# A graph-attention layer and a routed 16-expert layer on one core: shared down product two steps behind, the self score as a matmul, all expert slots filled at the start

## What was changed

The shared expert's down product, its addition and the store of its group move from lag -1 to lag -2. The order of the parts is new on PE, ACT and DVE. The self part of the score is added on PE by a matmul of the identity with the broadcast self column; ACT makes one copy of the four score tiles, scaled by 0.2, and DVE takes the maximum of that copy and the scores in PSUM. In the second stage the ring is filled at once: six weight loads are issued behind the first five tiles and the last group's store, and a later expert is loaded into the slot of the one just finished, five tiles behind. A new row of the table holds the count of loads that a tile's expert waits for; for experts 2 to 7 it is that of all eight slots.

```diff
-PREFETCH = 3
+PREFETCH = RING - 1
+BEHIND = 5
...
-            stages(sp, (2, expert_weights), (-1, store_group))
+            stages(sp, (2, expert_weights), (-2, store_group))
...
             def next_expert(m):
                 first = sp.value_load(table[0:1, 2, bass.ds(m, 1)], min_val=0, max_val=1)
-                done = m - PREFETCH if isinstance(m, int) else sp.to_reg(m - PREFETCH)
                 with sp.If(first == 1):
...
-                    if not (isinstance(m, int) and m <= PREFETCH):
-                        sp.wait_ge(s_const, 16 * CONSTS)
-                        sp.wait_ge(s_dn, done)
+                    sp.wait_ge(s_dn, m)
...
-            stages(sp, (-1, store_group), groups=late_groups)
-            for e in range(KEPT, PREFETCH):
+            stages(sp, (-2, store_group), groups=first_late)
+            stages(sp, (-2, store_group), groups=second_late)
+            for e in range(KEPT, RING):
                 sp.dma_start(ring[:, e].bitcast(F32), split_w[e - KEPT]).then_inc(s_w, 16)
...
                 if listed(j, AHEAD):
                     load_tile(j + AHEAD, (u + AHEAD) % 8)
-                if listed(j, 0):
-                    next_expert(j)
+                if listed(j, -BEHIND):
+                    next_expert(j - BEHIND)
...
                 act.wait_ge(s_nb, b + 1)
-                for j in range(GS):
-                    last = nc.scalar.activation(att[:, j], p_n[:, j * P:(j + 1) * P], ACT.Identity,
-                                                bias=hsb[:, p, j, O:O + 1])
-                last.then_inc(s_slope, 1)
+                nc.scalar.activation(att[:].rearrange("p j n -> p (j n)"), p_n[:], ACT.Copy, scale=SLOPE).then_inc(s_slope, 1)
...
-            stages(act, (0, copy_x2T), (-1, shared_silu), (3, norm1), (0, exp_logits), (2, exp_scores), (3, copy_xnT),
-                   (4, guess), (1, guess_last), (2, split_next), (-1, high0), (2, copy_probT), (-1, high1), (3, copy_h),
-                   (1, norm2), (0, rows_high), (3, split_shared), (3, slope), by_four=(norm2,))
+            stages(act, (2, slope), (0, copy_x2T), (2, exp_scores), (2, split_next), (0, exp_logits), (-1, shared_silu),
+                   (3, copy_xnT), (4, guess), (1, guess_last), (2, copy_probT), (0, rows_high), (1, norm2), (-1, high0),
+                   (-1, high1), (3, copy_h), (4, norm1), (3, split_shared), by_four=(norm2,))
...
-                nc.vector.scalar_tensor_tensor(att[:], att[:], SLOPE, att[:], ALU.mult, ALU.max).then_inc(s_att[0], 1)
+                nc.vector.tensor_tensor(att[:], att[:], p_n[:].rearrange("p (j n) -> p j n", j=GS),
+                                        ALU.max).then_inc(s_att[0], 1)
...
-            stages(dve, (1, add_graph0), (2, attention0), (1, add_graph1), (2, attention1), (1, add_graph2), (4, stats1_0),
-                   (1, add_graph3), (-1, gated0), (4, stats1_1), (0, route0), (4, deviation), (1, deviation_last),
-                   (0, route1), (-1, gated1), (0, route2), (0, route3), (4, newton0), (1, newton0_last), (0, route4),
+            stages(dve, (1, add_graph0), (1, add_graph1), (2, attention0), (2, attention1), (-2, sum0), (4, stats1_0),
+                   (-2, sum1), (1, add_graph2), (4, stats1_1), (1, add_graph3), (4, deviation), (1, deviation_last),
+                   (0, route0), (0, route1), (0, route2), (0, route3), (4, newton0), (1, newton0_last), (0, route4),
                    (4, newton1), (1, newton1_last), (0, route6), (4, newton2), (1, newton2_last), (0, route7),
-                   (4, newton3), (1, newton3_last), (-1, low0), (0, route8), (0, route9), (0, route10), (-1, low1),
-                   (2, split_next), (3, split_shared), (-1, sum0), (0, route11), (-1, sum1), (0, rows_low), (0, positions0),
-                   (0, route12), (0, positions1), (0, positions2), by_four=(stats1_0, route10, route12, positions2))
+                   (4, newton3), (1, newton3_last), (0, route8), (-1, gated0), (0, route9), (0, route10), (-1, gated1),
+                   (2, split_next), (0, route11), (0, route12), (3, split_shared), (-1, low0), (-1, low1),
+                   (0, rows_low), (0, positions0), (0, positions1), (0, positions2),
+                   by_four=(stats1_0, route10, route12, positions2))
...
                 dve.reg_load(experts[u % 4], table[0:1, 0, bass.ds(j + 0, 1)])
-                e = dve.value_load(table[0:1, 0, bass.ds(j + 0, 1)], min_val=0, max_val=E - 1)
-                dve.wait_ge(s_w, 16 * (e + 1))
+                loaded = dve.value_load(table[0:1, 5, bass.ds(j + 0, 1)], min_val=16 * KEPT, max_val=16 * E)
+                dve.wait_ge(s_w, loaded)
...
                 for j in range(GS):
                     dst = p_n[:, j * P:(j + 1) * P]
-                    last = nc.tensor.matmul(dst, hsb[:, p, j, O + 1:O + 2].to_broadcast([P, P]), ident,
+                    nc.tensor.matmul(dst, hsb[:, p, j, O + 1:O + 2].to_broadcast([P, P]), ident, start=False, stop=False)
+                    last = nc.tensor.matmul(dst, ident, hsb[:, p, j, O:O + 1].to_broadcast([P, P]),
                                             start=False, stop=j == GS - 1)
...
-            stages(pe, (0, transpose_x2), (-1, shared_gate), (0, logits), (-1, shared_up), (3, transpose_xn1),
-                   (2, transpose_prob), (3, project), (2, attend), (-1, shared_down), (0, ranks), (3, score_sums),
+            stages(pe, (0, transpose_x2), (-2, shared_down), (0, logits), (-1, shared_gate), (3, transpose_xn1),
+                   (2, transpose_prob), (-1, shared_up), (3, project), (2, attend), (0, ranks), (3, score_sums),
                    by_four=(transpose_x2,))
```

More of the change, by code:

```diff
@@ L55 @@
 EARLY = 4
-VALUES = 5
+VALUES = 6
 AHEAD = 5
@@ L62 @@
 EARLY_STORES = GROUPS - 4
-LATE = 1
 KEPT = 2
-PREFETCH = 3
+PREFETCH = RING - 1
+BEHIND = 5
 C_ID, C_LOW = 0, P
@@ L204, in build @@
         ej = sb("ej", [P, 8, 2], F32)
+        ej2 = sb("ej2", [P, 3, 2], F32)
         tv = sb("tv", [P, VALUES, 2], F32)
@@ L352, in each_group, with first_late, second_late @@
                 body(n, n % 4, n // 4)
-        def late_groups(eng, body):
-            for n in range(GROUPS, GROUPS + LATE):
-                body(n, n % 4, n // 4)
+        def first_late(eng, body):
+            body(GROUPS, 0, GROUPS // 4)
+        def second_late(eng, body):
+            body(GROUPS + 1, 1, GROUPS // 4)
         def ahead(n, u, r, lag):
@@ L507, in step_b @@
                     load_tile(j + AHEAD, (u + AHEAD) % 8)
-                if listed(j, 0):
-                    next_expert(j)
+                if listed(j, -BEHIND):
+                    next_expert(j - BEHIND)
             each_tile(sp, step_b)
+            for m in range(SLOTS + DRAIN - BEHIND, SLOTS):
+                next_expert(m)
             for i in range(BUFS):
@@ L707, in _ @@
             high0, high1 = gated_high(0), gated_high(1)
-            stages(act, (0, copy_x2T), (-1, shared_silu), (3, norm1), (0, exp_logits), (2, exp_scores), (3, copy_xnT),
-                   (4, guess), (1, guess_last), (2, split_next), (-1, high0), (2, copy_probT), (-1, high1), (3, copy_h),
-                   (1, norm2), (0, rows_high), (3, split_shared), (3, slope), by_four=(norm2,))
-            stages(act, (-1, shared_silu), (-1, high0), (-1, high1), groups=late_groups)
+            stages(act, (2, slope), (0, copy_x2T), (2, exp_scores), (2, split_next), (0, exp_logits), (-1, shared_silu),
+                   (3, copy_xnT), (4, guess), (1, guess_last), (2, copy_probT), (0, rows_high), (1, norm2), (-1, high0),
+                   (-1, high1), (3, copy_h), (4, norm1), (3, split_shared), by_four=(norm2,))
+            stages(act, (-1, shared_silu), (-1, high0), (-1, high1), groups=first_late)
             act.wait_ge(s_counted, 1)
@@ L1026, in _ @@
             nc.vector.tensor_scalar(ej[:, 6], ej[:, 0], float(E - 1 - PREFETCH), None, ALU.is_le)
+            nc.vector.tensor_scalar(ej[:, 7], ej[:, 0], 1.0, None, ALU.is_ge)
+            nc.vector.tensor_scalar(tv[:, 5], ej[:, 0], float(KEPT), float(16 * RING), ALU.is_ge, ALU.mult)
+            nc.vector.tensor_scalar(ej2[:, 0], ej[:, 0], 1.0, 16.0, ALU.add, ALU.mult)
             nc.vector.tensor_scalar(tv[:, 0], ej[:, 0], float(E - 1), None, ALU.min).then_inc(s_tb, 1)
@@ L1030, in _ @@
             nc.vector.tensor_copy(tv[:, 4], ej[:, 3])
-            nc.vector.tensor_tensor(tv[:, 2], ej[:, 3], ej[:, 6], ALU.mult).then_inc(s_tb, 1)
+            nc.vector.tensor_tensor(ej2[:, 2], ej[:, 7], ej[:, 6], ALU.mult)
+            nc.vector.tensor_tensor(ej2[:, 1], ej2[:, 0], tv[:, 5], ALU.max).then_inc(s_tb, 1)
             dve.wait_ge(s_tb, 10)
+            nc.vector.tensor_tensor(tv[:, 2], ej2[:, 2], ej[:, 3], ALU.mult)
+            nc.vector.tensor_scalar(tv[:, 5], ej2[:, 1], float(16 * KEPT), float(16 * E), ALU.max, ALU.min)
             nc.vector.tensor_scalar(tv[:, 1], ej[:, 5], float(E * REGION), None, ALU.min).then_inc(s_tb, 1)
```

(11 more changed lines are left out.)

## The program it belongs to

```python
def gnn(X, A, W, a):
    h = einsum('bnf,fo->bno', X, W)
    att_self = einsum('bno,od->bnd', h, a[0])
    att_neigh = einsum('bno,od->bnd', h, a[1])
    e = leaky_relu(att_self + swapaxes(att_neigh, 1, 2), 0.2)
    e = e + -1e9 * (1.0 - A)[None]
    alpha = softmax(e, axis=-1)
    return concatenate([einsum('bij,bjo->bio', alpha, h), h], axis=-1)

def ffn(x, ...):                       # 8192 tokens, 16 experts, top 3
    shared_out = swiglu(x @ shared_gate_up.T) @ shared_down.T
    affinity = sigmoid(x @ gate_w.T)
    _, sel = top_k(affinity + expert_bias, 3)
    gating = normalised affinity of the three
    routed_out = sum over the three of gating * expert(x)
    return shared_out + routed_out

x = x + gnn(layernorm(x), adj, ...)
x = x + ffn(layernorm(x), ...)
```

## The kernel as it stood

| what | value |
|---|---|
| timed runs, median | 996.52 us |
| the profiled execution, its own time | 992.49 us |
| its span in the profile | 990.4 us |
| PE busy | 854.4 us (86%) |
| VectorE (DVE) busy | 590.2 us (60%) |
| ScalarE (ACT) busy | 561.5 us (57%) |
| GpSimd (POOL) busy | 560.1 us (57%) |
| mean granted TensorE clock | 0.95 |

### One profiled run, no edit

How to read it: one execution, slowest core, us unless ns; L and a number is a source line. 1 busy time by engine, 2 the same in 40 slices (tenths; PEclk the granted TensorE clock), 3 DMA queues, 4 the chain that set the end, 5 groups by cost and what they waited for, 6 DMA issues and landing times.

```text
span 990.4 us, 25326 instructions
## 1 busy us (share of the span) xinstructions
PE 854.4 (86%) x5295; PEld 741.9 (75%) x5296; DVE 590.2 (60%) x1909; ACT 561.5 (57%) x1449; POOL 560.1 (57%) x445
## 2 busy tenths in 40 slices
PE   1688888878888866589999999999999989879994
PEld 1577777767777755478888888888888867768883
DVE  2588879868888755245555555555555544335552
ACT  2798978877887641235555555555555544425552
POOL 3127776774776665346656656666665545526564
PEclk9989999998999887699999999999999998989997
DMA  8466676654556335766666677766666887877573
GB/s 276 171 222 230 231 257 224 240 210 170 205 203 218 125 112 168 203 152 107 104 107 107 104 164 120 161 108 106 104 109 106 198 224 168 206 245 115 97 107 41
DMA packets 90253, 161.47 MB, mean 163 GB/s; under 512 B 11872, under 2 KB 76000, under 8 KB 86624
## 3 DMA queue, kind: packets, MB, share of 16 engines
q0 software_dynamic: 41728, 63.04, 34.4%
q1 hardware_dynamic: 47616, 97.09, 30.7%
q10 hardware_dynamic: 864, 0.84, 0.4%
HBM read 73.51 MB, written 87.41 MB: 162 GB/s over the span
## 4 chain that ended last, share of the span: by engine, by line
PE 57%; DMA 14%; DVE 9%; ACT 8%; issue 7%; SPq 3%; POOL 1%; POOLq 0%; DVEq 0%; ACTq 0%
PE bank L1187 16%; PE bank L1188 15%; PE bank L1189 15%; DMA ring<-split_w 6%; PE bank L1243 4%; PE bank L1273 4%; DMA ring<-in_weights 3%; DVE sxl L951 2%; DVE shl L963 2%; DMA xl<-lists 2%; ACT ring L629 1%; ACT ring L637 1%; PE bank L1161 1%; DMA out<-ysb,dest 1%; POOL lists L536 1%
## 5 line engine op out<-in xcount | busy, mean ns | idle before, releaser
L570 POOL DMA_INDIRECT out<-ysb,dest x208 | 323.6, 1556 | 257.4 <-ACT ysb L735 183.2
L536 POOL DMA_INDIRECT lists<-ring,pos x192 | 200.8, 1046 | 125.7 <-DVE pos L945 66.4
L1059 DVE TENSOR_TENSOR xTl<-bank,xTh 128x256 fp32r<-128x256 f32 x208 | 88.4, 425 | 195.1 <-ACT xTh L719 173.5
L724 ACT ACTIVATE hTh<-bank 128x256 fp32r<-128x256 f32 x208 | 79.8, 384 | 215.2 <-PE bank L1273 214.3
L1187 PE MATMUL bank<-ring,xTh 128*128 x416 | 187.1, 450 | 5.4 <-DVE xTl L1059 4.6
L1188 PE MATMUL bank<-ring,xTh 128*128 x416 | 168.2, 404 | 0.0
L1189 PE MATMUL bank<-ring,xTl 128*128 x416 | 167.9, 404 | 0.0
L1065 DVE TENSOR_TENSOR hTl<-bank,hTh 128x256 fp32r<-128x256 f32 x208 | 88.4, 425 | 85.7 <-ACT hTh L724 85.2
L1187 PE MATMUL bank<-ring,hTh 128*128 x416 | 135.0, 325 | 0.3 <-DVE hTl L1065 0.3
L719 ACT ACTIVATE xTh<-bank 128x256 fp32r<-128x256 f32 x208 | 79.9, 384 | 90.4 <-PE bank L1243 90.3
L1189 PE MATMUL bank<-ring,hTl 128*128 x416 | 117.5, 283 | 0.0
(11 more groups left out here) (148 smaller groups left out, 1694.3 us busy)
## 6 DMA issues: line engine op xcount, KB each, us to landing
xl<-lists SPq DMA_DIRECT2D x208, 136.5 KB, 2.1
split_w<-ring SPq DMA_DIRECT2D x14, 1536.0 KB, 5.9
ring<-split_w SPq DMA_DIRECT2D x14, 1536.0 KB, 6.6
ring<-in_weights SPq DMA_DIRECT2D x17, 768.0 KB, 7.9
X<-in_x POOLq DMA_DIRECT2D x16, 512.0 KB, 7.6
out<-X SPq DMA_DIRECT2D x16, 512.0 KB, 6.0
out<-ysb,dest POOLq DMA_INDIRECT x208, 3.9
lists<-ring,pos POOLq DMA_INDIRECT x192
```

What stands on the lines that cost most here:

```text
L536: nc.gpsimd.indirect_dma_start(out=lists, out_offset=bass.IndirectOffsetOnAxis(ap=pos[p][:, i:i + 1], axis=0), in_=x2[p][:, j, :], in_offs ...
L570: nc.gpsimd.indirect_dma_start(out=rows, out_offset=bass.IndirectOffsetOnAxis(ap=dest[u][:, 0:1], axis=0), in_=ysb[u][:], in_offset=None, ...
L724: nc.scalar.activation(hTh[:, u % 2].rearrange("p k t -> p (k t)"), p_hT[u % 2][:, 0:FF], ACT.Copy).then_inc(s_hh, 1)
L1059: nc.vector.tensor_tensor(xTl[:, u % 2].rearrange("p k t -> p (k t)"), p_xT[u % 2][:, 0:D], xTh[:, u % 2].rearrange("p k t -> p (k t)").bi ...
```

## A guess before measuring

The prediction took a round of waits between engines to set the first stage's step, and PE to bound the second stage. 26 us gained less 5 us lost made 21 us gained: 976 us, expected between 958 and 995 us.

## Measured

Slower: a run takes 3.9% more time than it did.

The changed kernel takes 1030.8 us (median of four runs) beside 993.4 us for the kernel before: a ratio of 1.039, with a 95% interval of 1.033 to 1.046. The change makes the kernel 4% slower.

The account below looks back on a forecast made before the run.

Parts of the forecast that it names:

- most of the 2.9 us of idle time a step could go: First stage: earlier halves and reordering remove most idle time between waits; new step 18.7 us, 26 us gained over 16 steps.
- the waits that the forecast named: First stage, per step: PE's down product waits 0.7 us for DVE's low halves, ACT's slope 2.3 us for score sums.
- its wait for DVE's low halves: First stage: PE's down product waits 0.7 us a step; the change lets it use halves made a step earlier.
- ACT's wait for the score sums: First stage: ACT's slope waits 2.3 us a step, part of the 2.9 us of idle time that could mostly go.
- about 1 us of PE a step: First stage: PE gets as much again as its score row product, so it needs about 18.4 us a step.
- 11 us lost at its start: Second stage: six weight loads hold the sixth tile to about 437 us, from 426; with lower clock, costs about 11 us.
- 6 us given back: Second stage: fewer and earlier loads afterwards return some 6 us of the 19 us of idle time.
- 5 us lost in all: Second stage, bound by PE: its net effect, 5 us longer.
- about as long as estimated: Second stage's start: six weight loads in a row, estimated at 4 to 5 us each when they overlap.
- The forecast's strongest way to the other side: New first-stage waits cancel the step's gain, weight burst costs 15 us: 1011 us; slower by over 1% had chance 0.11.

## Looking back

### Why the prediction was wrong

The forecast was 976 us, 21 us faster than the 996.5 us known then; the kernel takes 1030.8 us beside 993.4 us, 37 us slower.

**The main cause** is a round that the forecast did not have. One expert's weights pass through a single staging buffer in each step of the first stage: loaded, split into high halves on ACT and low halves on DVE, stored, loaded again. The change put ACT's high halves right behind the exponentials of the scores, in front of the silu of the shared expert, a copy and the guess of the square roots for the norms. DVE waits for that guess before it gets to the low halves, and only these free the buffer. In the step that was followed through, the round is 8.4 us of load, 6.7 us of ACT, 6.4 us of DVE and 1.5 us of issue: 23.0 us, the whole step. Over eleven steps the mean step went from 20.9 to 24.4 us, 37.9 us in all, which is the loss. With the high halves alone moved back behind the guess, and the rest of the change kept, the kernel took 998.9 us: 3.2 of the 3.9 per cent were gone, and ACT no longer waited for a load. With the order kept and the load cut to a sixteenth of its columns it took 1004.6 us. Before, the load had mostly landed when ACT came to it (1.5 us of waiting in all); after, ACT waited 28.7 us for it.

The Trainium skill ("Trainium Kernel Development and Optimization", Best Practices) asks for double buffering so that DMA overlaps with compute. The traces agree in part: with one buffer the overlap still worked in the kernel before, where ACT's wait for the load stood late in its list and cost 1.5 us in all; no run has a second buffer.

**The step that failed** was "most of the 2.9 us of idle time a step could go". Each of PE, DVE and ACT was busy for 17.4 us of a step of 20.3 us; I took the 2.9 us between for time that the new order frees, added 1 us of PE for the new product, and put the step at 18.7 us, 1.6 us less. It became 3.4 us longer (20.9 to 24.4 us over the same eleven steps). I looked at the waits that the change takes away and not at the wait that each part meets at its new place. The load had no wait worth a row before, but only because its consumer came late in ACT's list.

**What became of the waits that the forecast named.** I wrote that the down product would work on halves made a step earlier, so that its wait for DVE's low halves goes. In the changed kernel it did go: 11.9 us in 13 waits between 60 and 345 us before, none after. ACT's wait for the score sums, the larger of the two, stayed: from 60 to 385 us 31.0 us in 12 waits before and 27.8 us in 14 after. And a new one came, which the forecast did not have: PE waits 46.1 us in front of the ranks for ACT's copy of h, which stands near the end of ACT's list; that wait was absent before.

Waits moved again when these were taken away. DVE makes the low halves near the end of a step, and PE takes the down product near the start of the next. With the high halves moved back, and ACT's copy of h moved forward as well, the wait in front of the ranks fell from 39.9 to 1.6 us, but PE waited 24.3 us for the low halves in 13 steps, and the kernel took 998.7 us against 998.9 us. So the reordering gains nothing even without the reload round: with the high halves alone moved back, the eleven steps still took 240.5 us against 230.1 us before. What holds them there stays open. In one trace a round from one down product to the next, over PE, ACT and DVE, adds up to 21.6 us, but no run took it apart.

**The self score as a product: no difference.** I had put about 1 us of PE a step on the path. With the self score back as a bias the changed kernel took 1029.5 us, and with the high halves late as well 999.4 us against 998.9 us: no difference in either setting. In the first, ACT still waited 26.2 us for the load, so the reload round set the step whatever PE had to do. In the second the reason is not shown: without the product PE ran 1355 matmuls in 205.1 us from 60 to 310 us, with it 1460 in 204.9 us, at granted clocks of 0.88 and 0.94. The work that was saved came back as a lower clock, and ACT's four copies cost some more, so a cost of the product may be hidden in this comparison.

**The second stage came out near the forecast, partly by luck.** I had 11 us lost at its start, 6 us given back, 5 us lost in all. The change loads six experts at once in front of the sixth tile. I had this tile back by 11 us, from 426 us; but the tile that landed at 426 us before was the seventh, and PE had begun with the sixth at 419.5 us. From the first tile load to the sixth tile on PE it takes 33.5 us after (442.70 to 476.22 us) and 14.4 us before (405.13 to 419.52 us), a loss of 19.1 us; from there to the end it takes 570.9 us before and 552.4 us after, a gain of 18.5 us. So the net is 0.6 us lost, and that part of the change alone on the kernel before took 989.3 us, 0.998 of it. The mechanism was right, a stall at the start and a gain behind it, and the six loads took about as long as estimated (28.0 us from the first issue to the tile's landing); but the loss was nearly twice and the gain three times its forecast size, and the two errors cancel.

The Trainium skill ("DMA: Bandwidth & Descriptors", Queues, rings and completion order) says that each DMA engine consumes a ring's descriptors in order. The trace agrees for this case: the 136.5 KB tile load behind six loads of 1536 KB on the same queue took 22.7 us, against a median of 2.1 us over all tile loads.

The forecast's strongest way to the other side was a new round of waits in the first stage together with a burst of loads that costs 15 us, 1011 us in all. It had the right kind of cause, but it put the new round at nothing gained where 37.9 us were lost over eleven steps, and the burst cost nothing in the end.

### What to carry to other kernels

When the order of an engine's list is changed, follow each moved part to the wait in front of it, and close the round: a part that waits for a DMA, put early in an in-order list, makes all that stands behind it wait too, and if the buffer is freed only behind that work, the load's full time enters the step. A wait that does not show in the profile may be hidden by its place; add landing time, the parts behind it and the parts up to the release, and compare the sum with the step. And a stall at a stage's start can be given back where it removes loads later: count both stretches, and from the same tile in both kernels.

### What the runs showed of the hardware that was not expected

A wait of TensorE can cost twice. In the windows from 200 to 320 us the granted clock was 0.96 before and 0.87 after. In the changed kernel, after PE had waited 4.3 us for the addition of the shared product, the gate product's matmuls follow each other at 0.43 us, and the granted clock from 255 to 260 us is 0.54. In the run with the high halves moved back and h copied earlier, behind 6 us in which PE had worked without a wait, the same matmuls follow at 0.23 us, with a granted clock of 1.00 from 294.5 to 297 us. These are the spacings of the 1.2 and 2.4 GHz levels. First the changed kernel, then that run:

```profile
255.78 0.43 PE bank L1199
256.21 0.43 PE bank L1200
```

```profile
294.78 0.23 PE bank L1200
295.00 0.23 PE bank L1198
```

So PE's busy time is no fixed sum of work. With h copied earlier PE was busy for 81.9 of 90 us from 230 to 320 us (545 matmuls, granted clock 0.92), against 76.7 us in the run without that move (541 matmuls, 0.95), at the same time for the kernel (998.7 and 998.9 us). And taking work from PE need not make it less busy: without the self product it ran 105 matmuls fewer from 60 to 310 us, at a clock of 0.88 in place of 0.94, and was busy 0.2 us longer.
